# Windowed attention with an expert mixture on one core: scores three heads ahead, two jobs moved to GpSimd

**Profiler page.** The page is one execution under the profiler, slowest core; times in us unless marked ns, Lnnn a source line. Parts: engine busy times, 40 slices in busy tenths (PEclk is TensorE's granted clock), DMA queues, the critical chain, the costliest instruction groups (busy, mean ns, idle before and its releaser), DMA issues. The chain is left out here.

```text
span 1034.0 us, 27712 instructions
## 1 busy us (share of the span) xinstructions
PE 955.5 (92%) x7688; PEld 916.8 (89%) x7688; DVE 843.8 (82%) x2206; ACT 765.8 (74%) x2031; POOL 453.1 (44%) x636
## 2 busy tenths in 40 slices
PE   3999698999999999999984999999999999999994
PEld 3887588999989899889874999999999999999994
DVE  5876699888888888888854888888888888888884
ACT  3666687898989898989853766777667776677763
POOL 4000022333333333333343565666656666666665
PEclk9999899999999999999996999999999999999998
DMA  3889321454545453546424222222212222222210
GB/s 112 295 304 307 119 62 51 106 142 109 136 109 132 106 137 105 140 100 145 102 70 165 35 42 35 38 38 38 41 27 38 45 45 51 32 41 37 36 21 21
DMA packets 73988, 96.05 MB, mean 93 GB/s; under 512 B 15389, under 2 KB 48800, under 8 KB 73824
## 3 DMA queue, kind: packets, MB, share of 16 engines
q1 hardware_dynamic: 56640, 77.96, 27.7%
q0 software_dynamic: 17312, 17.67, 10.7%
HBM read 63.70 MB, written 35.53 MB: 96 GB/s over the span
## 5 line engine op out<-in xcount | busy, mean ns | idle before, releaser
L912 ACT ACTIVATE weights_qkv<-weights_qkv,low 128x256 f32<-128x256 f32 (+1 forms) x512 | 242.2, 478 | 32.2 <-DVE low L722 31.7
L1290 ACT ACTIVATE hid<-ps_experts,b_s 128x256 f32<-128x256 f32 x312 | 130.8, 473 | 134.3 <-PE ps_experts L1355 134.3
L1184 POOL DMA_INDIRECT out<-y,target x78 | 154.6, 1982 | 120.3 <-DVE y L1259 108.3
L1009 PE MATMUL ps_attend<-pt,v_m 128*128 128x192 f32 (+1 forms) x1536 | 203.2, 282 | 2.0 <-DVE pt L733 0.2
L733 DVE TENSOR_TENSOR pt<-ps_attend,pt 128x512 fp32r<-128x512 f32 (+1 forms) x256 | 158.8, 621 | 49.3 <-ACT pt L925 48.9
L1009 PEld LDWEIGHTS ps_attend<-pt,v_m 128*128 128x128 f32 x1536 | 188.2, 191 | 3.9 <-issue 3.9
L676 POOL MEMSET v_m<- 128x128 f32 x128 | 26.9, 210 | 352.2 <-PE ps_attend L1009 255.7
L1370 PE MATMUL ps_experts<-w_hi,h_hi 128*128 128x256 f32 x624 | 178.7, 286 | 0.0
L1355 PE MATMUL ps_experts<-xgt_hi,w_hi 128*128 128x256 f32 x624 | 176.2, 282 | 1.7 <-DVE xgt_lo L1220 1.7
L1370 PE MATMUL ps_experts<-w_lo,h_hi 128*128 128x256 f32 x624 | 175.5, 281 | 0.0
L1370 PE MATMUL ps_experts<-w_hi,h_lo 128*128 128x256 f32 x624 | 175.5, 281 | 0.0
(11 more groups left out here) (163 smaller groups left out, 2123.3 us busy)
## 6 DMA issues: line engine op xcount, KB each, us to landing
weights_qkv<-in_w SPq DMA_DIRECT2D x15, 1024.0 KB, 6.6
weights_qkv<-in_x SPq DMA_DIRECT2D x16, 512.0 KB, 4.2
qk_hi<-weights_qkv SPq DMA_DIRECT2D x16, 512.0 KB, 3.8
qk_lo<-weights_qkv SPq DMA_DIRECT2D x16, 512.0 KB, 4.7
q_st<-qk_hi SPq DMA_DIRECT2D x128, 64.0 KB, 2.9
k_st<-qk_hi SPq DMA_DIRECT2D x128, 64.0 KB, 2.9
xn_rows<-weights_qkv SPq DMA_DIRECT2D x8, 512.0 KB, 5.6
k_st<-qk_lo SPq DMA_DIRECT2D x64, 64.0 KB, 2.9
```

The costliest lines, as they stand in the source:

```text
L912: ins = act.activation(wt[:, ring, at_tile(i)], wt[:, ring, at_tile(i)], ACT.Exp, bias=low[:, ring, i:i + 1], scale=-1.0, accum_out=total[ ...
L1009: ins = pe.matmul(ps[:, bank_o, o:o + z - a], v_m[:, ring, vv, t, :], w[:, a:z], start=(j == 0 and t == 0 and p == 0), stop=(j == HC - 1 a ...
L1184: pool.indirect_dma_start(out_tokens, bass.IndirectOffsetOnAxis(ap=target[:, h:h + 1], axis=0), y[:, h], None, bounds_check=T - 1, oob_is_ ...
L1290: ins = act.activation(hid[:, n % 2, j], ps[:, bank_h[n], j * ROWS:(j + 1) * ROWS], ACT.Relu, bias=b1[:, ds(e * FC + 2 * n + j, 1)])
```

**Old kernel.**

| what | us |
|---|---|
| median of three runs | 1034.97 (1027.32 to 1035.57) |
| the profiled execution | 1035.74, span 1034.0 |
| TensorE, busy in the span | 955.5 (92%) |
| VectorE | 843.8 (82%) |
| ScalarE | 765.8 (74%) |
| GpSimd | 453.1 (44%) |

**Computes.**

```python
xn = layernorm(x)
qkv = xn @ Wqkv + bqkv                      # 16 heads of width 16
scores = q @ k.T * scale                    # per head, 512 x 512
scores = where(|i - j| <= 64, scores, min)  # the band
out = softmax(scores) @ v
attn = out @ Wout + bout
gating = softmax of the two largest of (xn @ router_w + router_b)
ffn = sum over experts e: gating[e] * (relu(xn @ w1[e] + b1[e]) @ w2[e] + b2[e])
return x + attn + ffn
```

**Modification.** Scores, masks and slots: TensorE scores head n + 3 in head n, VectorE masks it there, and `wt` has four slots (`WT = 4`). ScalarE's order of exponentials stays. `xb` gets a tile of its own.

GpSimd takes the copy that repeats the inverse (from VectorE) after the fill of the eighth head of a group, and the split of the group's output, hi (from ScalarE) and lo (from VectorE), after the fill of the next group's second head.

Weighted values: the stationary operand is cut to the first 80, 96, 112 or 128 columns, those that the heads so far can have filled; the first product of a group's first head keeps 128.

Placing of tokens: its pieces lie in heads 3 to 6, 11, 12 and 14 of batch 0 and 3, 5, 11 and 13 of batch 1; the table is sent in batches 2 to 7, 11 rows per batch and 9 in the last, from head 2 on. The bias is added in heads 12 to 15.

SyncE loads stacks 2 and 3 of a batch before it waits for the projection, w1 after the store of the output, w2 between stacks 4 and 5.

```diff
+        WT = 4
-        wt = g.pool[:, spare:spare + 2 * SPAN].rearrange("p (r w) -> p r w", r=2)
+        wt = g.pool[:, spare:spare + WT * SPAN].rearrange("p (r w) -> p r w", r=WT)
+        xb = sb("xb", [P, TB, D])
-        low = sb("low", [P, 2, TB])
+        low = sb("low", [P, WT, TB])
...
                 def batch(b, first, last=False):
                     next_stack(b, 2)
+                    next_stack(b, 3)
                     if not first:
                         sp.wait_ge(s_done, 2 * b + START)
                         sp.sem_inc(g.tick, 1)
...
+                def repeat_inverse(u):
+                    pool.wait_ge(s_rec, u + 1 + START)
+                    pool.sem_inc(g.tick, 1)
+                    pool.tensor_copy(inv[:], inv_s[:].unsqueeze(3).to_broadcast([P, TB, HC, DH])).then_inc(s_inv, 1)
+
+                def split_output(u, c, fresh):
+                    pool.wait_ge(s_a, u + 1 + START)
+                    pool.sem_inc(g.tick, 1)
+                    if not fresh:
+                        pool.wait_ge(s_proj, u - c + START)
+                        pool.sem_inc(g.tick, 1)
+                    pool.tensor_copy(a_hi[:, c], inv_t[:]).then_inc(s_ahi, 1)
+                    pool.wait_ge(s_ahi, u + 1 + START)
+                    pool.sem_inc(g.tick, 1)
+                    pool.tensor_tensor(a_lo[:, c], inv_t[:], a_hi[:, c].bitcast(F32), ALU.subtract).then_inc(s_alo, 1)
...
+                        if j == HC - 1:
+                            repeat_inverse(2 * b + n // HC)
+                        if j == 1 and not (first and n == 1):
+                            split_output(2 * b + n // HC - 1, (n // HC - 1) % DC, first)
...
-                    m, ring = heads * b + k, k % 2
+                    m, ring = heads * b + k, k % WT
                     if half == 0:
                         v.wait_ge(s_s, m + 1 + START)
                         if not fresh:
-                            v.wait_ge(s_t, 2 * m - 2 + START)
+                            v.wait_ge(s_t, 2 * (m - WT + 1) + START)
...
                             lo_of_weights(b, n, half)
-                            if not (last and n + 2 >= heads):
-                                mask(b, n + 2, half)
+                            if not (last and n + 3 >= heads):
+                                mask(b, n + 3, half, first and n == 0)
...
-                            ins = pe.matmul(ps[:, bank_o, o:o + z - a], v_m[:, ring, vv, t, :], w[:, a:z],
+                            rows = P if j == 0 and p == 0 else max(80, DH * (j + 1))
+                            ins = pe.matmul(ps[0:rows, bank_o, o:o + z - a], v_m[:, ring, vv, t, 0:rows], w[:, a:z],
...
-                        if not (last and n + 2 >= heads):
-                            scores(b, n + 2)
+                        if not (last and n + 3 >= heads):
+                            scores(b, n + 3)
```

More of the change, by code:

```diff
@@ L609, in batch @@
                         sp.sem_inc(g.tick, 1)
[L610 removed]
+                        sp.dma_start(out_rows[ds(b - 1, 1)].rearrange("b p t d -> (b p) t d"), xb[:]
                                      ).then_inc(s_out, 16)
[L612 to L618, removed]
                         sp.wait_ge(s_wload, 32 * b - 32 + START)
@@ L679, in batch @@
                                          ).then_inc(s_vm, 1)
-                        if first and n == heads - 1:
-                            pool.wait_ge(s_placed, 1 + START)
[L682 to L695, removed]
+                        if j == HC - 1:
+                            repeat_inverse(2 * b + n // HC)
+                        if j == 1 and not (first and n == 1):
+                            split_output(2 * b + n // HC - 1, (n // HC - 1) % DC, first)
+                        if second and n == heads - 1:
+                            pool.wait_ge(s_placed, 1 + START)
+                        if not first and not second:
+                            sent = LAST_SENT if last else SENT
+                            if n == 2:
+                                copy_entries(b, sent)
+                            if 2 <= n <= sent // 2 + 1:
+                                send(2 * n - 4)
+                                send(2 * n - 3)
+                            if n == sent // 2 + 2 and sent % 2:
+                                send(sent - 1)
+                            if n == heads - 2 and not last:
+                                pool.wait_ge(s_sent, 16 * SENT * (b - 1))
+                                pool.sem_inc(g.tick, 1)
+                        if n == heads - TB:
                             if first:
@@ L720, in mask @@
                         cols = at_tile(i)
-                        bank = bank_s[ring][i // 2]
+                        bank = bank_s[k % 2][i // 2]
                         ins = v.tensor_tensor_reduce(
@@ L950, in batch @@
                             inverse_out(2 * b + n // HC - 1, first and n == HC)
-                        if n % HC == 1 and not (first and n == 1):
-                            hi_of_output(2 * b + n // HC - 1, (n // HC - 1) % DC, first)
-                        if first and n == 10:
+                        if first and n == 13:
                             act.wait_ge(s_gap, 1 + START)
@@ L1038, in _ @@
                 scores(0, 1, True)
+                scores(0, 2)
                 pe.wait_ge(s_in, 48 + START)
```

102 lines of the change are left out of this document (53 added, 49 removed).

**Effect.** The kernel now needs 3.0% less time.

The changed kernel takes 997.68 us (median of 10 runs, 994.34 to 1005.57), the kernel before on the same chip 1029.43 (10 runs): ratio 0.970, 95% interval 0.966 to 0.974. The forecast was 1005, with a range of 997 to 1018. The profiled execution took 997.81.

A forecast was written before the change was run, and what follows sets the result against it. It took a ring of waits between ScalarE and VectorE as the bound, 3.02 us per ordinary head. Batches 2 to 7 (-23.7), batches 0 and 1 (-6.9) and tail (+1.0) gave -29.6 from 1035.74: 1005, range 997 to 1018.

The forecast's parts named there:

- narrow loads: Weighted values on TensorE: loading fewer weight columns saves 0.10 us per head on average, 0.12 at the upper end.
- the rival on narrow loads: Weighted values: loading fewer columns saves nothing, ordinary heads at 2.80 us, 8 us lost in all, 1013 us; chance 12%.
- The ring: Ordinary heads: hi parts, lo part, masks and exponentials each wait for the one before, 3.02 us, 0.3 more than TensorE needs.
- three things that could be late next: Ordinary heads after the change: ScalarE's own work 2.73 us, TensorE 2.72, or transposes waiting for the lo part 2.80.
- the second ring: A head's second transposes wait for the previous head's lo part: two heads take 5.60 us, one 2.80, 2.75 with narrow loads.
- Neither is the bound: Moving copies and a subtraction off ScalarE (0.63 us) and VectorE (0.69 for the subtraction) per eight heads was counted at nothing.
- (a): ScalarE's own work in an ordinary head, 3.02 us less its waits: 2.73 us, already without the moved copy.
- the pair's 0.088: Load-and-matmul pair of 192 columns in the weighted values: 0.088 us if fewer weight columns are loaded, against 0.108.
- TensorE is the bound: Rival for the kernel before: looking ahead gives nothing, time falls by 12.8 less 1 us, 1023 us; chance 8%.
- Transfers at nothing: SyncE's loads of stacks and weights: issues and landing fit as now, so the new order was counted at nothing.
- Placement: Token placement in batches 0 and 1: excess of 8.4 us against 7.4 at present, the two batches together -6.9.
- Tail: After the last head nothing covers GpSimd's output split: +1.0 us, bounds 0.5 and 3.

The follow-up runs named there:

- look-ahead alone: Changed kernel with GpSimd's jobs back on VectorE and ScalarE, all 128 weight columns loaded and token pieces in their old heads; SyncE's new order stays: 1010.04 us.
- full width: Changed kernel with the weighted values loading all 128 weight columns throughout: 1000.48 us, ratio 0.972.
- jobs back: Changed kernel with the inverse's repeat and the output's lo part back on VectorE, the hi part back on ScalarE: 1006.66 us, ratio 0.977.
- two heads ahead: Changed kernel with scores and masks two heads ahead again instead of three, all else as changed: 1023.03 us, ratio 0.992.
- the last experiment: Changed kernel with VectorE taking both lo parts of a head before it masks: 992.83 us, and 991.51 when run again.
- narrow loads in the kernel before: Kernel before with only the weighted values' stationary operand cut to fewer columns: 1031.83 us, ratio 1.001.
- lo parts first: Changed kernel with both lo parts of a head ahead of its masks on VectorE, run twice: 992.83 and 991.51 us.
- SyncE's old order: Changed kernel with stack 3, then output store and load of x, then the fourth stack, w1 and w2 together: 1041.57 us, ratio 1.011.

**Why the prediction came out as it did.**

The sign came as forecast, the time within the range though near its lower end, and the batch to 0.03 us. That last is luck: three terms inside the batch were sized wrong, and they cancel. In us of a steady batch:

| term | forecast | measured | from |
|---|---|---|---|
| look-ahead with SyncE's order (full width, jobs in place) | -2.95 | -2.25 | 51.75 to 49.50, look-ahead alone |
| narrow loads | -1.0 | -0.70 | full width |
| jobs moved | 0 | -1.2 | jobs back |
| together | -3.95 | -3.98 | 51.75 to 47.77 |

(The forecast's first line is its 3.95 less the 1.0 that the rival on narrow loads put on them. Measured one at a time the last two overlap by 0.17.)

**The ring** was read rightly: two heads ahead bring it back, with 3.02 per head and 71 waits. Of the three things that could be late next, I put the second ring first (2.75) and ScalarE just under it (2.73). It is ScalarE, at 2.71. The second ring binds after long heads, and there it was worth the 8 us that the last experiment took. At full width it shows in ordinary heads too: 2.70 and 2.85 in turn are 2.78 on average, against the 2.80 of the forecast for full width. Half of the 0.18 that narrow loads save takes it to 2.69, just under ScalarE's 2.71.

**"Neither is the bound"** is the step that failed. I costed the removal of the copies from ScalarE and VectorE at nothing, since (a) counted ScalarE's ordinary work without them. But an engine with 2.71 of work in a period of 2.71 has no room for a copy of 0.63 once in eight heads, and a mean of 44.25 busy of 47 doesn't say where the idleness lies: it lies at the two projections (waits of up to 1.3 us for their transposes). VectorE does pause in most ordinary heads, but its copy stood ahead of a lo part for which the second ring waits. Put back, ScalarE's copy makes heads 2 and 10 about 0.3 us longer, VectorE's copy heads 0 and 8 by as much; the stretch grows by 10.3 us in all.

**Narrow loads**: the pair's 0.088 was right (0.086), the saving too small (0.18 a head, not 0.12, as the wide pair of 192 columns took 0.117 and not the 0.108 of 128 columns), and its worth too large: where ScalarE holds the head, it doesn't come through. The rival in which narrow loads give nothing falls with the loads themselves; that TensorE is the bound falls with two heads ahead and with the narrow loads in the kernel before.

**GpSimd**: repeat and subtraction took 0.614 and 1.286, forecast 0.64 and 1.3; hidden with 1.26 to spare per group. The Trainium skill ("GPSIMD Engine Reference", section 4.1) sends elementwise work to VectorE because two-input work is about twice as slow on GpSimd. The price agrees (1286 against 690 ns in the earlier trace rows, 1.86 times). Whether the advice would have cost anything here isn't shown: the 10.3 us are the two copies', and the subtraction stood in time in which VectorE waits. For the copies the slower engine had the time, and the faster ones didn't at that place.

VectorE is rid of a stall, too. In the earlier trace rows the output's subtraction took up to 1114 ns, over 1000 in seven of its 16 cases, each with an addition of GpSimd beside it. In jobs back, where the additions have moved to heads 12 to 15, the same subtraction on VectorE takes 686 to 727, so their new place is enough to remove the stall. Now GpSimd reads more, and VectorE's masks keep their 410 to 428 ns, its lo parts 547 to 695. The Trainium skill ("SBUF — State Buffer", Who interferes with whom) has a VectorE instruction with two SBUF inputs share its second read port with GpSimd; the masks and lo parts have one input in PSUM, and the rows agree with it.

**Transfers at nothing** is right for the order that the change writes, and only for it: with three heads ahead the old order costs 45 us, more than the whole change brings. "As now" was misread, though: in the kernel before, too, SyncE stood at the wait for the projected sum ahead of the fourth stack, and TensorE waited for that stack in head 10 of most batches (waits of the kernel before from 218 to 500 us, SyncE's queue first):

```profile
SPq L609 <- DVE weights_qkv L755: 55.2, 5, 11.0
...
PE ps_attend L981 <- DMA k_st<-qk_hi: 4.6, 6, 1.4
```

Heads 10 and 11 took 6.74 together on average there (batches 2 to 6, first transpose to first transpose), but 6.04 with two heads ahead and the new order, where no such wait is left. So some 0.7 of the table's 2.25 are most likely SyncE's order and not the ring, to which I had put down all stops; no run has the new order alone.

**Placement**: batches 0 and 1 gave -7.0 with the start, -6.9 forecast; with the pieces left in their old heads 2.8 of that would be lost. **Tail**: +0.8, forecast +1.0.

**The absolute time**: 29.6 off 1035.7 gave 1006; the profile shows 997.8. The attention stage accounts for 30.7 of the 37.9, the expert stage for 7.2 that no part of the change explains. For the stage that changes the forecast was 1.1 off; the rest is the expert stage's pace.

**What to carry to other kernels.**

When a ring of engines is cut by looking one unit further ahead, ask which engine has no idle moment in an ordinary unit, and move whatever else it does, and what stands ahead of its inputs on other engines, to an engine that has the time, even a slower one. A look-ahead also moves the date at which its data is due: the order of a queue that loads it belongs to the same edit, and a wait in the middle of that queue can cost more than the look-ahead gains. Then look once more at the order of the work that the look-ahead made free; here that was another 8 us.

**What the runs showed of the hardware.**

The same loop of matmuls in the expert stage runs at two paces. From the first expert matmul to the end five profiles take 475.2 to 476.1 us (the kernel before, two ahead, narrow loads in the kernel before, and lo parts first both times) and eight take 467.1 to 468.5; in the window of the tables the granted clock is 1.00 at either pace. The code of the stage is the same in all. In lo parts first, the window that showed 869 matmuls above:

```profile
700.00:800.00 100.00, 100.00 (x853) 100.00 (x852) 86.78 (x129) 71.36 (x130) 63.45 (x51) 1.00 0.25 39
```

Most runs of one kernel lie in two groups about 8 us apart as well (before: 1025 to 1028 and 1034 to 1036, with one between; after: 994 to 998 and 1002 to 1006). What sets the pace is open; it is why whole times of single profiles don't compare within 1% and the stretch does.

A stop of TensorE can cost more than its length. In SyncE's old order a stop of 4.9 us was followed by 3.4 us at half clock, another, of 3.9 us in the batch after next, by 6.8.
